# Adding the residual input and the FFN bias with two GpSimd additions instead of two accumulating DMAs

### What does this kernel compute?

```python
h = jnp.maximum(_layernorm(x), 0.0)
# inside L0, residual = h
e = jnp.sum(q[d_all] * k[s_all], axis=-1) / np.sqrt(HD)      # edges and self loops
p = jnp.exp(e - m[d_all])
agg = segment_sum(p / z[d_all] * v[s_all], d_all)
att = agg.reshape(n, NH * HD) @ Wo + bo
x1 = h + att
h1 = _layer_norm(x1, g2, b2)
l0 = x1 + gelu(h1 @ W1 + bf1) @ W2 + bf2
x = x + l0                                                    # x of the inputs
h2 = jnp.maximum(_layernorm(x), 0.0)
out = x + relu(((1 + eps) * h2 + segment_sum(h2[src], dst)) @ gW1 + gb1) @ gW2 + gb2
```

### What does the change do?

The two accumulating DMAs are gone. The sync engine loads x of a group into a buffer `xg` beside the load of `vg`, on the same semaphore. GpSimd computes `xb = nodes + bf2` after `add_attention` and then `xb = xb + xg`, each 128 x 896 float32, and `add_ffn` adds the FFN's PSUM to `xb` and writes `nodes`. The loads of a group now wait for `xb` of two groups earlier (before: for `agg` of two groups earlier). The copy of bf2 into `bias_rows` at the start of the stage is gone, and GpSimd's loop is peeled once instead of twice.

```diff
--- before.py
+++ after.py
@@ -431,6 +431,7 @@
         sg = cC.two(G, RW)
         beside = Carve(arena)
         beside.at = cB.at
+        xg = beside.two(G, HID)
         vg = beside.two(G, HID)
         qg = cC.two(G, HID)
         top_c = cC.two(G, NH)
@@ -439,9 +440,9 @@
         rden = cC.two(G, NH)
         xT = cC.two(GW)
         gT = cC.two(FC, GW)
+        xb = cC.two(G, HID)
         hn2 = cC.take(G, HID)
         gelu_load = cC.take(1)
-        bias_rows = cC.take(G, HID)
         h2b = cC.two(G, HID)
         lnC = [Norm(f"lnC{t}", cC) for t in range(2)]
         rstd2, nmr2 = cC.two(G), cC.two(G)
@@ -452,10 +453,9 @@
         sg_in, ng_in = sem2("sg_in"), sem2("ng_in")
         attend_s = sem("attend_s")
         low1_s, w_cs, num_s, agg_s = (sem(n) for n in ("low1_s", "w_cs", "num_s", "agg_s"))
-        x_added, bias_added = sem("x_added"), sem2("bias_added")
-        (aggT_ps, aggT_s, att_ps, x1_s, hn2_s, hnT2_ps, hnT2_s, ff1_ps, gelu_s, ff2_ps, x2_s,
+        (aggT_ps, aggT_s, att_ps, x1_s, hn2_s, hnT2_ps, hnT2_s, ff1_ps, gelu_s, ff2_ps, xsum_s, xb_s, x2_s,
          h2_s) = (sem(n) for n in ("aggT_ps", "aggT_s", "att_ps", "x1_s", "hn2_s", "hnT2_ps", "hnT2_s",
-                                   "ff1_ps", "gelu_s", "ff2_ps", "x2_s", "h2_s"))
+                                   "ff1_ps", "gelu_s", "ff2_ps", "xsum_s", "xb_s", "x2_s", "h2_s"))
 
         h0_s = sem("h0_s")
         h2_stored = sem2("h2_stored")
@@ -491,6 +491,7 @@
         out_stored = sem("out_stored")
 
         LAST_DMAS = 3
+        NG_DMAS = 2
         LAST = (BATCHES - 1) % 2
         BW = 16 * B
         GWAIT = 16 * G
@@ -543,6 +544,13 @@
                 sp.sem_inc(zeroed, 1)
 
 
+            def load_x(g, k, to, done):
+                if last_group(g):
+                    for (p0, p1), n, rows_x in last_parts(a["x"]):
+                        sp.dma_start(to[k][p0:p1, 0:n, :], rows_x).then_inc(done[k], 16)
+                else:
+                    sp.dma_start(to[k], by_group(a["x"], g)).then_inc(done[k], 16)
+
             q_rows = by_step(q_edges)
             for t in range(Q_RING):
                 sp.wait_ge(qs_out[t], 32 * G)
@@ -571,8 +579,9 @@
                 for k in range(2):
                     g = i * 2 + k
                     if not first:
-                        sp.wait_ge(agg_s, g - 1)
+                        sp.wait_ge(xb_s, g - 1)
                         settle(sp)
+                    load_x(g, k, xg, ng_in)
                     sp.dma_start(vg[k], by_group(kv_tab, g)[:, :, HID:2 * HID]).then_inc(ng_in[k], 16)
                     if not (first or isinstance(g, int) and g < 4):
                         store_h2(g - 4, k)
@@ -882,19 +891,11 @@
 
             def add_x(g, k):
 
-                pool.wait_ge(hn2_s, g + 1)
-                settle(pool)
-                if last_group(g):
-                    for (p0, p1), n, rows_x in last_parts(a["x"]):
-                        pool.dma_start(nodes[p0:p1, LASTG * G:LASTG * G + n, :], rows_x, accum_op=ALU.add).then_inc(x_added, 16)
-                else:
-                    pool.dma_start(nodes[:, bass.ds(g * G, G), :], by_group(a["x"], g), accum_op=ALU.add).then_inc(x_added, 16)
-
-            def add_bias(g, k, added):
-
-                pool.wait_ge(x_added, added)
-                settle(pool)
-                pool.dma_start(nodes[:, bass.ds(g * G, G), :], bias_rows, accum_op=ALU.add).then_inc(bias_added[k], 16)
+                pool.wait_ge(x1_s, g + 1)
+                nc.gpsimd.tensor_tensor(xb[k], nodes[:, bass.ds(g * G, G), :], bf2[:].unsqueeze(1).to_broadcast([P, G, HID]), ALU.add)\
+                    .then_inc(xsum_s, 1)
+                pool.wait_ge(xsum_s, g + 1)
+                nc.gpsimd.tensor_tensor(xb[k], xb[k], xg[k], ALU.add).then_inc(xb_s, 1)
 
             def group_c(i, first):
                 for k in range(2):
@@ -905,16 +906,11 @@
                     settle(pool)
                     for j in range(G):
                         gather(sg[k][:, j, :], states0, node_idx[k][:, j:j + 1], sg_in[k])
-                    if not (first or isinstance(g, int) and g < 3):
-                        add_bias(g - 3, 1 - k, (g - 2) * 16)
                     if not first:
                         add_x(g - 2, k)
-            repeat(pool, PAIRS, group_c, peel=2)
-            add_bias(2 * PAIRS - 3, 1, 16 * (2 * PAIRS - 2))
+            repeat(pool, PAIRS, group_c)
             add_x(2 * PAIRS - 2, 0)
-            add_bias(2 * PAIRS - 2, 0, 16 * (2 * PAIRS - 1))
             add_x(2 * PAIRS - 1, 1)
-            add_bias(2 * PAIRS - 1, 1, 16 * (2 * PAIRS - 1 + LAST_DMAS))
 
 
             for k in range(2):
@@ -1757,7 +1753,6 @@
 
 
             dve.wait_ge(patch_io, 32)
-            nc.vector.tensor_copy(bias_rows, bf2[:].unsqueeze(1).to_broadcast([P, G, HID]))
             for k in range(2):
                 nc.vector.tensor_copy(node_idx[k][:], sum_i[:, k * G:(k + 1) * G]).then_inc(sum_idx, 1)
 
@@ -1794,7 +1789,7 @@
                 if not (isinstance(g, int) and g < 3):
                     norm_scale(dve, lnC[1], g - 2, rstd3[1 - k], nmr3[1 - k])
                 dve.wait_ge(w_cs, n)
-                dve.wait_ge(ng_in[k], i * 16 + 16)
+                dve.wait_ge(ng_in[k], i * 16 * NG_DMAS + 16 * (NG_DMAS + (LAST_DMAS - 1 if last_group(g) else 0)))
                 states = sg[k][:, :, 0:HID].rearrange("p j (h d) -> p j h d", d=HD)
                 nc.vector.tensor_tensor(states, states, w[0].unsqueeze(3).to_broadcast([P, G, NH, HD]), ALU.mult)\
                     .then_inc(attend_s, 1)
@@ -1827,13 +1822,12 @@
                 settle(dve)
                 norm_stats(dve, lnC[0], g + 1, [column(nodes, g * G + j) for j in range(G)])
 
-            def add_ffn(g, k, added):
+            def add_ffn(g, k):
 
                 dve.wait_ge(ff2_ps, g + 1)
-                dve.wait_ge(bias_added[k], added)
+                dve.wait_ge(xb_s, g + 1)
                 tiles = two_banks(4 * k + 2)[0].rearrange("p (j f) -> p j f", j=G)
-                here = nodes[:, bass.ds(g * G, G), :]
-                nc.vector.tensor_tensor(here, tiles, here, ALU.add).then_inc(x2_s, 1)
+                nc.vector.tensor_tensor(nodes[:, bass.ds(g * G, G), :], tiles, xb[k], ALU.add).then_inc(x2_s, 1)
                 dve.wait_ge(x2_s, g + 1)
                 settle(dve)
                 norm_stats(dve, lnC[1], g + 1, [column(nodes, g * G + j) for j in range(G)])
@@ -1846,7 +1840,7 @@
                         add_attention(g - 1, 1 - k)
                     attend(g, k, i, not (first and k == 0))
                     if not first:
-                        add_ffn(g - 2, k, i * 16)
+                        add_ffn(g - 2, k)
                     if not last_group(g):
                         loop_maxima(g + 1, 1 - k, i + k)
             loop_maxima(0, 0, 0)
@@ -1855,7 +1849,7 @@
             norm2(2 * PAIRS - 1, 1, 2 * PAIRS - 1)
             norm_scale(dve, lnC[1], 2 * PAIRS - 2, rstd3[1], nmr3[1])
             for k in range(2):
-                add_ffn(2 * PAIRS - 2 + k, k, 16 * PAIRS)
+                add_ffn(2 * PAIRS - 2 + k, k)
                 norm_scale(dve, lnC[1], 2 * PAIRS - 1 + k, rstd3[k], nmr3[k])
```

### What did one profiled run look like?

The page is one execution under the profiler, slowest core; times in us unless marked ns, Lnnn a source line. Parts: engine busy times, 40 slices in busy tenths (PEclk is TensorE's granted clock), DMA queues, the critical chain, the costliest instruction groups (busy, mean ns, idle before and its releaser), DMA issues.

```text
span 4845.8 us, 21987 instructions
## 1 busy us (share of the span) xinstructions
PE 476.5 (10%) x2321; PEld 339.9 (7%) x2321; DVE 2778.0 (57%) x4395; ACT 2159.0 (45%) x2238; POOL 3416.4 (71%) x3611
## 2 busy tenths in 40 slices
PE   4620000000000000000189000000000000000005
PEld 2410000000000000000067000000000000000003
DVE  7836888988998988888778222222222222222224
ACT  4414445544455555544367344444444444444431
POOL 4676777777777777777554677777777777777766
PEclk9655555555555555555599555555555555555558
DMA  9995666666666666666455233333333333333324
GB/s 360 382 372 171 211 210 217 212 212 213 213 213 213 214 215 213 214 213 213 139 118 124 94 104 103 103 105 104 103 102 102 102 102 107 103 102 103 104 98 136
DMA packets 235399, 816.50 MB, mean 168 GB/s; under 512 B 67021, under 2 KB 93677, under 8 KB 185162
## 3 DMA queue, kind: packets, MB, share of 16 engines
q1 hardware_dynamic: 77464, 457.58, 24.7%
q0 software_dynamic: 143152, 344.65, 24.3%
q10 hardware_dynamic: 14722, 13.70, 0.9%
HBM read 455.06 MB, written 354.21 MB: 167 GB/s over the span
## 4 chain that ended last, share of the span: by engine, by line
POOL 59%; issue 26%; DMA 8%; PE 5%; DVE 2%; ACT 1%; POOLq 0%; SPq 0%; ACTq 0%; DVEq 0%
POOL arena L632 58%; DMA q_edges<-arena 6%; PE ps L1285 2%; PE ps L1274 2%; DMA arena<-states,node_idx 1%; POOL q_edges L636 0%; PE ps L1306 0%; ACT arena L1119 0%; POOLq L120 0%; PE ps L1265 0%; PE ps L1298 0%; SPq L529 0%; DVE arena L1914 0%; DMA arena<-h_tab,idx 0%; DVE arena L1701 0%
## 5 line engine op out<-in xcount | busy, mean ns | idle before, releaser
L632 POOL DMA_INDIRECT arena<-h_tab,idx x1568 | 1482.0, 945 | 520.5 <-issue 500.2
L632 POOL DMA_INDIRECT arena<-kv_tab,idx x1568 | 1485.1, 947 | 514.5 <-issue 503.5
L1874 DVE SCALAR_TENSOR_TENSOR ps<-arena,keep,ps 128x128 f32<-128x128 f32 x98 | 42.9, 438 | 1500.8 <-ACT ps L1162 1500.8
L1162 ACT COPY ps<-arena 128x2048 f32<-128x2048 f32 x98 | 351.6, 3587 | 948.1 <-DMA arena<-h_tab,idx 948.1
L1066 ACT COPY arena<-arena 128x1024 f32<-128x1024 f32 x196 | 375.6, 1916 | 552.3 <-DVE arena L1701 552.3
L1586 DVE TENSOR_TENSOR_SCAN ps<-arena,ps 128x256 f32<-128x256 f32 (+2 forms) x584 | 501.4, 859 | 0.0
L1169 ACT COPY arena<-arena 128x1024 f32<-128x1024 f32 x196 | 379.1, 1934 | 212.9 <-DVE arena L1882 212.9
L1882 DVE TENSOR_TENSOR_SCAN arena<-arena,ps 128x1024 f32<-128x1024 f32 x196 | 437.5, 2273 | 10.4 <-DVE ps L1874 0.5
L1701 DVE TENSOR_TENSOR_SCAN arena<-arena,ps 128x1024 f32<-128x1024 f32 x196 | 442.9, 2260 | 0.1
L1033 ACT COPY ps<-arena 128x1024 f32<-128x1024 f32 x196 | 363.5, 1887 | 6.1
L1637 DVE TENSOR_TENSOR arena<-arena,ps 128x1024 f32<-128x1024 f32 x196 | 230.4, 1217 | 178.2 <-DMA arena<-kv_tab,idx 178.2
(11 more groups left out here) (240 smaller groups left out, 2380.2 us busy)
## 6 DMA issues: line engine op xcount, KB each, us to landing
states<-arena SPq DMA_DIRECT2D x98, 1152.0 KB, 5.4
q_edges<-arena SPq DMA_DIRECT2D x98, 1024.0 KB, 5.9
arena<-q_edges SPq DMA_DIRECT2D x98, 1024.0 KB, 7.8
states<-arena SPq DMA_DIRECT2D x98, 1024.0 KB, 4.0
arena<-kv_tab,idx POOLq DMA_INDIRECT x1568, 2.8
arena<-h_tab,idx POOLq DMA_INDIRECT x1568, 2.5
kv_tab<-arena ACTq DMA_DIRECT2D x14, 896.0 KB, 11.2
arena<-kv_tab SPq DMA_DIRECT2D x14, 448.0 KB, 5.4
```

What stands on the lines that cost most here:

```text
L632: pool.indirect_dma_start(to, None, tab, bass.IndirectOffsetOnAxis(ap=at, axis=0)).then_inc(done, 16)
L1162: nc.scalar.copy(rows_now, rows[k].rearrange("p b f -> p f b")).then_inc(rows_turned, 1)
```

### What were the times without the change?

| | before |
|---|---|
| median of 3 runs | 4846.83 us |
| lowest, highest | 4845.99, 4847.91 us |
| profiled execution, its own time | 4847.91 us |
| span in its trace | 4845.8 us |
| busy over the whole span | POOL 71%, DVE 57%, ACT 45%, PE 10% |
| 2440 to 2640 us (inside stage C): busy us of 200 | PE 185.47, DVE 164.94, ACT 148.72, POOL 97.15 |
| the same stretch: granted clock, DMA share, GB/s | 0.99, 0.58, 130 |
| `add_ffn`, first and last start | 2462.6 us, 2677.7 us |

### Did it help?

The edit cost 0.86% of the run time.

| | before | after |
|---|---|---|
| median | 4846.62 us (4 runs) | 4889.10 us (4 runs) |
| lowest, highest | 4845.99, 4847.91 us | 4886.36, 4891.02 us |
| ratio to before, 95% interval | | 1.0086, 1.0074 to 1.0098 |
| span in the trace | 4845.8 us | 4884.2 us |
| first gather of stage C to first gather of stage D | 2409.25 to 2688.25: 279.0 us | 2406.54 to 2729.00: 322.5 us |

The kernel is slower by 42.5 us by the medians (38.4 us between the two spans). All of it lies in stage C: the 13 spacings from one group's `attend` to the next take 43.4 us more. The stages that the change does not touch came out 4 us shorter in this trace, and the start of stage C 1 us.

What follows compares the result with a forecast made beforehand. The prediction took VectorE and TensorE to be tight in stage C's periods of about 17 us. VectorE held 35 us, less 1 us for the removed copy, gave 4880 us, range 4845 to 4910.

Steps and rivals of the forecast that it cites:

- The removed DMAs give nothing: Stage C: no engine's path waited on the accumulating DMAs, so removing them was priced at no gain.
- The copy of bf2 gives back 1 us: Start of stage C: the 1.09 us copy ahead of the first gathers lies on the path; removing it gives back 1 us.
- The additions start behind the last gather, as `norm2` runs on VectorE: Each stage C group: input is ready early, but GpSimd's additions start after the last gather, as norm2 then attend run.
- An addition takes 1.6 us: GpSimd, two a group: twice a memset's 0.9 ns an element, estimated as 1.6 us an addition, 3.2 us a pair.
- VectorE is held for 2.7 us a group, 35 us in all: VectorE beside GpSimd's additions: held for most of each, about 2.7 us a group over 13 groups, 35 us.
- What is held is lost one for one: Stage C: the 35 us for which VectorE is held was counted in full as lost time, less 1 us.
- VectorE's delay reaches TensorE and nothing takes it up: Between norm2 and attend's last product: delaying VectorE also delays TensorE, busy almost throughout, whose transposes start when that product ends.
- The case for no change, that GpSimd yields: GpSimd's pair stretches into its idle time, VectorE loses nothing, the copy's 1 us is left: 4846 us; within 0.2% had 0.30.

### Why was the prediction right, and which term was too small?

The change replaced two accumulating DMAs a group by two GpSimd additions. It made the kernel slower by 0.86% (1.0074 to 1.0098 of the time before), 42.5 us.

**The main cause.** GpSimd's additions run beside VectorE instructions that then wait for their end. In one group of the trace a VectorE product of 7 columns, 0.17 us in the kernel before, took 2.54 us and ended 0.03 us after the first addition, and the seven scalings of `norm2` after it took 3.25 us instead of 1.89 us, beside the second: 3.7 us in that group, 36.1 us over the 14 groups. The 13 spacings between groups grew by 43.4 us in total, from periods of 17.0 us to 20.6 us. With two additions of nearly the same length (1.77 and 1.78 us), moved to moments where VectorE ran statistics or an addition out of PSUM, the kernel took 0.9994 of the time before (0.9985 to 1.0004). With the additions left where they were but cut to 8 of 896 columns it took 0.9996 (0.9986 to 1.0005). With one addition instead of two it was 20.8 us slower than before.

**The removed DMAs give nothing: right.** No engine had waited for them in a way that counted. From 2440 to 2640 us the share of time in which the DMA engines were busy fell from 0.58 to 0.31, and with the additions out of the way the time stayed as before.

**The copy of bf2 gives back 1 us: right.** The first `node_idx` copies start with the end of their wait, where they had started 1.00 us after it.

**The additions start behind the last gather, as `norm2` runs on VectorE: right.** They could have started at 2553.2 us, behind `add_attention`, but the seven gathers in the same queue kept them until 2557.30 us. In the last spacing, where no gathers stood ahead, they started during the statistics, and VectorE's product took 0.24 us and the scalings 1.89 us.

**An addition takes 1.6 us: too small.** The additions took 2.09 and 1.77 us, 3.9 us a pair instead of 3.2 us.

**VectorE is held for 2.7 us a group, 35 us in all: right in sum.** The product and the scalings were busy for 36.1 us longer than before. The groups differ, though: the hold was 3.7 us in six of them, 1.3 to 2.3 us in five in which the statistics came later, 4.0 us in the first, where the scalings met both additions, and under 0.1 us in each of the last two.

**What is held is lost one for one: the term that was too small.** The forecast priced the loss at the time for which VectorE is held. The 13 spacings grew by 43.4 us, more than the 36.1 us of hold. When the statistics came late the product was held for less, but as a rule the scalings still ended 1.6 us after the second addition: a group with 2.3 us of hold had a period of 20.7 us, as those with the long hold. The last spacing grew by 1.6 us with no hold in it, as TensorE was late with the projection. The forecast's 35 us less 1 us gave 4880 us, 9 us under the measured 4889.1 us, inside its range of 4845 to 4910 us.

**VectorE's delay reaches TensorE and nothing takes it up: right, with more behind it than was said.** TensorE, which had no wait for `norm2` in 200 us of stage C, waited for it nine times in the steady part, 24.4 us in total. The forecast did not see that the delay closes a loop through GpSimd: the `node_idx` copy at 2547.77 us, 1.05 us until the first gather, 8.48 us until the first addition at 2557.30 us, 3.94 us until the second one ends, 1.62 us until `norm2` is done at 2562.86 us, and 5.52 us until the next copy at 2568.38 us, in sum 20.6 us. With one addition the same loop is 1.05 + 8.47 + 1.78 us, then 2.10 us until `norm2` is done and 5.52 us until the next copy, in sum 18.92 us, which is the spacing in that kernel. This also says why the lower clock of TensorE counts for little: as long as the statistics, which wait for its projection, are done before the second addition starts, TensorE is outside this loop. A period at full clock took 20.70 us and the next, at a mean of 0.85, 20.61 us; in the one behind it (21.17 us), and in the last spacing, TensorE was late enough to show.

**The case for no change, that GpSimd yields: wrong here.** It was drawn from gathers that took 1.83 us beside `attend`'s products instead of 0.95 us, with VectorE's products at their usual 1.09 us. For gathers that held again: with the additions moved, one gather beside these products took 2.97 us and the products 1.08 us. For additions it is VectorE that waited. The Trainium skill, SBUF — State Buffer, "Who interferes with whom", says that a VectorE instruction with two SBUF inputs, or one in a mode that uses two ports, and a GpSimd instruction that reads SBUF exclude each other, that the one issued first makes the other wait in full, and that a VectorE instruction with at most one SBUF input, outside such modes, is not affected. The trace agrees on the full wait for the product with two SBUF inputs (2.54 us for 0.17), and the scalings waited too (3.25 us for 1.89). Which one was issued first the trace does not settle: the product's record starts 0.42 us ahead of the addition's, and the product was held all the same, while ahead of a small addition, with a lead of 0.43 us, it took its usual 0.17 us. The runs also agree that statistics, and an addition with one input in PSUM, go on undisturbed beside an addition (1.45 us and 1.08 us). Whether a GpSimd instruction that only writes would hold them was not tried.

### What carries over to other kernels?

Before giving elementwise work to an idle GpSimd, read what VectorE runs at the very moment at which GpSimd's queue will reach it: here 3.9 us of additions a group cost 3.6 us at one place in the queue, and 3.6 us of additions cost nothing at another, though GpSimd was idle enough for both. Work behind gathers in an in-order queue starts when they are issued, not when its input is ready; splitting the gathers and putting each addition beside VectorE's statistics, or beside an instruction that reads PSUM, took the loss back. But even there nothing was won, as the DMAs that were removed had held up nobody.

### What did the runs show of the hardware?

- A VectorE instruction of 7 columns was held for 2.4 us by a GpSimd addition. An instruction whose size does not explain its duration is the mark of such a hold in a timeline; the wait is inside its busy time and shows in no list of VectorE's waits.
- The kernel with the moved additions has one such hold too: a VectorE instruction of 56 columns with two SBUF inputs fell beside an addition and took 1.51 us instead of 0.18 us.
- An addition of 128 x 896 float32 on GpSimd took 1.77 to 1.79 us. It took 2.09 us in the form with `nodes` and the broadcast bf2, but 1.77 us with `xg` and the same broadcast, at another moment. The moment is not the reason: beside VectorE's statistics, in the last two groups, the form with `nodes` took 2.08 us too. What the other 0.3 us is, was not tried.
- After an idle time of 3.63 us ahead of the transposes, TensorE's granted clock was 0.50 (1.2 GHz) from 2563 to 2568 us and 1.00 (2.4 GHz) again from 2569 us. The seven transposes took 1.75 us instead of 0.98 us. That period did not get longer by it; the next one took 0.5 us more.
